# A two-layer decoder on one core: earlier token loads, a two-bank output projection, copies on ScalarE, and halves that take turns

## The diff under test

- First loads: the token loads of the first four units follow eleven small loads at once. `Wo` is rearranged by six transfers in HBM and six loads, in place of 48 small loads. Weights that only second parts use come ahead of the first second part. The bucket is cleared after the first two setup copies, from a zeroed tile in runs of `CLEAR` (1888) elements in place of 128. Setup scratch moves from the first slot's `big` to tiles of late weights.
- Output projection: a token tile's result has a bank of its own, and matmuls alternate between the banks.
- Copies: values (`projv`), the key half of the bucket transposes (`hashT`) and `w_k` are copied by ScalarE in place of VectorE.
- GpSimd adds the output projection's bias and `lnx_b`; the gain of `L_X` is folded into two VectorE instructions.
- The query-side position bias is added by VectorE on the way to the maximum, in place of four matmuls a unit.
- The order of units: twenty first parts, then second and first parts in turn. `ORDER` and `BANKS` are new throughout.

```diff
+LEAD = 4
+CLEAR = max(f for f in range(1, E1 * F + 1) if BUCKET // P * D % f == 0)
 def jobs():
-    units = [("a", n) for n in range(UNITS)] + [("b", n) for n in range(UNITS)]
+    a, b = ([(kind, n) for n in range(UNITS)] for kind in "ab")
+    head = UNITS // HALVES + LEAD
+    units = a[:head] + [x for pair in zip(b, a[head:]) for x in pair] + b[len(a[head:]):]
     yield from (Job(kind, n, k % SLOTS, k // SLOTS) for k, (kind, n) in enumerate(units))
...
-WIDTH = dict(scores=4, scoresT=4, w_scores=4, hash=2, hashT=2, pv=2, t_hidden=2, w_ctx=2, g_out=3, shift=0)
+WIDTH = dict(scores=4, scoresT=4, w_scores=4, hash=2, hashT=2, pv=2, out=2, t_hidden=2, w_ctx=2, g_out=3, shift=0)
...
# sync
-            sp.wait_ge(sem["setup"], N_SETUP)
-            for dst, src in loads1:
-                sp.dma_start(dst, src).then_inc(sem["weights"], 16)
-            for dst, src in loads:
-                sp.dma_start(dst, src).then_inc(sem["weights"], 16)
+            for dst, src in by_half:
+                sp.dma_start(dst, src).then_inc(sem["wo_out"], 16)
...
-            for s, i, job in STEPS_OF["sp"]:
+            for k, (s, i, job) in enumerate(STEPS_OF["sp"]):
+                if k == SLOTS:
+                    later_weights()
+                if (s, i, job) == FIRST_B["sp"]:
+                    weights_of_b()
                 step(At(sp, sem, place, s, i, job), s, i, job)
...
# scalar: the clear, now after the two setup copies
-            for h in range(HALVES):
-                act.dma_start(bucket[h * BUCKET:(h + 1) * BUCKET].rearrange("(t p) d -> p t d", p=P),
-                              zeros[:].unsqueeze(1).to_broadcast((P, BUCKET // P, D))).then_inc(sem["cleared", h], 16)
             act.wait_ge(sem["setup_pe"], 1)
             activate(embT[:, 0:127], bank(0)[:, 0:127], ACT.Copy).then_inc(sem["setup_act"], 1)
             act.wait_ge(sem["setup_pe"], 2)
             activate(tabT[:, 0:127], bank(1)[0:H, 0:127], ACT.Copy).then_inc(sem["setup_act"], 1)
+            for h in range(HALVES):
+                rows_of = bucket[h * BUCKET:(h + 1) * BUCKET].rearrange("(p t) d -> p (t d)", p=P)
+                act.dma_start(rows_of.rearrange("p (k f) -> p k f", f=CLEAR),
+                              cleared[:, 0:CLEAR].unsqueeze(1).to_broadcast((P, BUCKET // P * D // CLEAR, CLEAR)))\
+                   .then_inc(sem["cleared", h], 16)
...
# vector: the query-side bias
                 if s == "scores":
...
+                    if i == 2:
+
+                        with_bias = probs[u].rearrange("p t f -> p (t f)").rearrange("p (j x k) -> p j x k", j=4, k=S)
+                        for t in range(TU):
+                            x = slice(QUAD * t, QUAD * (t + 1))
+                            m = dve.tensor_tensor(with_bias[:, :, x, :], sc[:, :, x, :],
+                                                  bias[:].rearrange("p (j x) k -> p j x k", j=4), ALU.add)
+                        follow(u, m)
+                        sc = with_bias
                     done(dve.tensor_reduce(smax[u][:].rearrange("p (j x) -> p j x", j=4)[:, :, 0:8], sc, AX.X, ALU.max),
                          "smax")
...
# tensor
-                    if i == 2:
-                        for j in (0, 2, 1, 3):
-                            r = slice(S * (j // 2), S * (j // 2 + 1))
-                            mm(bank(b0 + j).rearrange("p (t f) -> p t f", t=TU), ident2[r, :],
-                               biasQ[r, j % 2, :].unsqueeze(1).broadcast_to((S, TU, QUAD * S)), start=True, stop=False,
-                               skip_group_check=True)
...
                 if s == "out":
                     at.wait_ge("aT")
...
-                    b = take(at, 1)
+                    b = take(at, 2)
                     free(at, b, "res")
-                    for t in range(TU):
+                    free(at, b + 1, "res")
+
+                    for flip_t in range(TU):
                         for h in range(2):
                             for bb in range(2):
+                                t = bb ^ flip_t
                                 r = slice(S * bb, S * (bb + 1))
-                                m = mm(bank(b)[r, tile(t)], aT[u][r, P * t + S * h:P * t + S * (h + 1)],
+                                m = mm(bank(b + t)[r, 0:D], aT[u][r, P * t + S * h:P * t + S * (h + 1)],
                                        wo[i][r, h, :], start=(h == 0), stop=(h == 1))
```

More of the change, by code:

```diff
@@ L84 @@
        "t_out w_q w_k w_v w_scores w_ctx w_out g_hidden g_out",
-    act="stats xT proj hash hashT maxT shift headsT m_hidden choose t_x t_hidden w_q w_v w_shift w_ctx g_hidden",
-    dve="stats norm projv hash b_scale hashT scores pv out m_out choose rank tiles t_hidden t_out mix gateT w_k w_v "
+    act="stats xT proj projv hash hashT maxT shift headsT m_hidden choose t_x t_hidden w_q w_k w_v w_shift w_ctx g_hidden",
+    dve="stats norm hash b_scale scores pv out m_out choose rank tiles t_hidden t_out mix gateT w_v "
         "w_shift w_scale w_ctx w_out g_out",
-    pool="proj b_scale maxT out scatter gather w_scale",
+    pool="norm proj b_scale maxT out scatter gather w_scale w_out",
 )
@@ L96, in takes_part @@
         return i == 0
+    if engine == "pool" and s == "norm":
+        return i in (L_O1, L_O3)
     if s == "w_v":
@@ L150 @@
[L150 to L167, removed]
@@ L215 @@
[L215 removed]
+    sp=("01230123001212012330301102213320031102213320031102213354200545434415514412245453454534455345145145454455145435"
+        "34545445534541514545445514543534545454534541514502133003220211133002202311001220323003101222133454500454455345"
+        "45045454455445225445544552454545454455004455445544054544455114545454545522555233100032221110003332221110003332"
+        "221110003332221032"),
@@ new lines @@
+    pool=("01200310122331020120312012312001200131312031022001230213113302230123001332031101200301221312103323022123003130"
+        "32110120030122131210332302212300313032110120031022113021332321213211332131311313331313313113131131331313313113"
+        "13113313130210302320113210022302310330201320123123130003122112301002301232311123000132210201313023120221300101"
+        "31223302003011312323231002013330322002031122200021000222033232200102131310003220213121220021011313030022032331"
+        "312122002101131303002203233131212200210113130300220323313121220020332232"),
+)
@@ L247 @@
     "wc_ps": ("w_ctx", 1, "pe"), "wc_a": ("w_ctx", 1, "act"), "wc_v": ("w_ctx", 1, "dve"),
-    "wo_ps": ("w_out", 1, "pe"), "wo": ("w_out", 1, "dve"),
+    "wo_ps": ("w_out", 1, "pe"), "wo": ("w_out", 1, "dve"), "wo_b": ("w_out", 1, "pool"),
     "g_ps": ("g_hidden", 1, "pe"), "g_h": ("g_hidden", 2, "act"), "g2_ps": ("g_out", 1, "pe"),
     "g_base": ("g_out", 1, "dve"), "g_prod": ("g_out", 2, "dve"),
-    "ln_mv": ("stats", 1, "dve"), "ln_log": ("stats", 1, "act"), "ln_guess": ("stats", 1, "act"),
-    "ln_out": ("norm", 1, "dve"), "xT_ps": ("xT", 1, "pe"), "xT": ("xT", 1, "act"),
+    "ln_mv": ("stats", 1, "dve"), "ln_log": ("stats", 1, "act"), "ln_guess": ("stats", 1, "act"), "ln_out": ("norm", 1, "dve"), "ln_b": ("norm", 1, "pool"), "xT_ps": ("xT", 1, "pe"), "xT": ("xT", 1, "act"),
 }
 SLOT_SIGNALS = ("step", "x_in", "ctx_in", "saved", "scattered", "gathered", "tile_in", "out_done")
-OTHER = ("setup", "setup_pe", "setup_v", "setup_act", "weights0", "weights", "b1_out", "bias_dup")
+OTHER = ("setup", "setup_pe", "setup_v", "setup_act", "weights0", "weights", "weights_b", "wo_out", "b1_out", "bias_dup")
 def sequence(engine):
@@ L343, in decoder_kernel @@
         epsc = sb("epsc", [P, 2])
-        biasQ, biasT = sb("biasQ", [P, 2, QUAD * S]), sb("biasT", [P, 2, QUAD * S])
+        bias, biasT = sb("bias", [P, H, S]), sb("biasT", [P, 2, QUAD * S])
         pos, gate = sb("pos", [P, UNITS * TU], U32), sb("gate", [P, UNITS * TU])
@@ L366, in decoder_kernel @@
         lnlog, rstd = slots("lnlog", [P, TU]), slots("rstd", [P, TU, 4])
-        hbm, hbr = (slots(n, [P, TU, 2 * H]) for n in ("hbm", "hbr"))
+        hbm, hbr = ([x[:, :, 2 * H * k:2 * H * (k + 1)] for x in xn] for k in range(2))
         hbs = hbm
@@ L407, in decoder_kernel @@
         bucket = nc.dram_tensor("bucket", (HALVES * BUCKET, D), F32, kind="Internal").ap()
+        wo_kept = nc.dram_tensor("wo_kept", (3, 2, S, P), F32, kind="Internal").ap()
         b1_kept = nc.dram_tensor("b1_kept", (E0, P, FC), F32, kind="Internal").ap()
-        emb, embT, tabT = big[0][:, 0:P], big[0][:, P:2 * P], big[0][0:H, 2 * P:3 * P]
-        bias0 = big[0][0:S, 1024:2048].rearrange("p (h k) -> p h k", h=H)
-        bias0T = big[0][0:S, 2048:3072].rearrange("p (h k) -> p h k", h=H)
-        whash_raw = big[0][:, 512:512 + 2 * NBK].rearrange("p (n k) -> p n k", n=2)
-        wo_raw = [big[0][:, 3072 + P * k:3200 + P * k] for k in range(2)]
-        vbias = [big[0][:, 3328 + P * k:3456 + P * k] for k in range(2)]
-        e_b1, b1T = big[0][0:E0, 3584:3584 + F], big[0][:, 640:640 + E0 * FC].rearrange("p (e c) -> p e c", e=E0)
```

(94 more changed lines are left out.)

203 lines of the change are left out of this document (103 added, 100 removed).

## What the kernel has to compute

```python
# x, ctx: (128, 64, 128) float32; 16 heads of 8; LN = layer norm over the last axis
def L0_attn(x):                    # pre-norm attention whose logits get an affinity term, then an MLP
    y = LN(x); q, k, v = y@Wq, y@Wk, y@Wv
    qb, kb = softmax(q@Whq), softmax(k@Whk)              # 32 buckets a head
    a = softmax(q@k.T / sqrt(8) + 0.1 * qb@kb.T)
    x = (a@v)@Wo + x
    return x + relu(LN(x)@W1 + b1)@W2 + b2
x = LN(x + L0_attn(x))
x = LN(x + attention(x, ctx, ctx))                       # 16 heads of 8, biases
x = LN(x + top1_of_8_experts(x))                         # 128 -> 512 -> 128, relu, times the gate
x = LN(x + causal_attention(x, relative_position_bias))  # 16 heads of 8
x = LN(x + LN(x + attention_softmax_over_heads(x, ctx))) # 16 heads of 64, softmax over axis=1
x = LN(x + top2_of_4_experts(x))                         # dense, gelu
```

## Baseline

| | |
|---|---|
| median of 3 runs | 3529.3 us (3528.72 to 3531.51) |
| the profiled execution, its span | 3542.53 us, 3540.8 us |
| TensorE (PE) busy | 3000.2 us, 85% |
| VectorE (DVE) busy | 2421.2 us, 68% |
| ScalarE (ACT) busy | 1391.6 us, 39% |
| GpSimd (POOL) busy | 838.8 us, 24% |
| mean granted TensorE clock | 0.899 of full speed |

### Profiler output for the unedited kernel

The page is one execution under the profiler, slowest core; times in us unless marked ns, Lnnn a source line. Parts: engine busy times, 40 slices in busy tenths (PEclk is TensorE's granted clock), DMA queues, the critical chain, the costliest instruction groups (busy, mean ns, idle before and its releaser), DMA issues.

```text
span 3540.8 us, 115935 instructions
## 1 busy us (share of the span) xinstructions
PE 3000.2 (85%) x50377; PEld 2391.6 (68%) x50377; DVE 2421.2 (68%) x6249; ACT 1391.6 (39%) x3032; POOL 838.8 (24%) x637
## 2 busy tenths in 40 slices
PE   0687888788787788878888898999999999999997
PEld 0475666566566666666667777787777777777776
DVE  0648686777765656656666666777877777777775
ACT  0233333333333333323244454454455445544443
POOL 0323333433332223322311111111221122112210
PEclk9987888878887878888898999999999999999998
DMA  9800000000111211111022222200000000000000
GB/s 288 236 7 19 11 14 13 16 13 14 49 46 47 58 53 46 43 52 31 19 63 61 58 57 63 63 17 14 14 9 12 14 13 10 12 14 14 10 9 6
DMA packets 231264, 142.68 MB, mean 40 GB/s; under 512 B 25181, under 2 KB 217440, under 8 KB 230760
## 3 DMA queue, kind: packets, MB, share of 16 engines
q1 hardware_dynamic: 151112, 88.19, 8.9%
q10 hardware_dynamic: 75552, 38.67, 3.7%
q0 software_dynamic: 4096, 8.40, 0.8%
HBM read 78.55 MB, written 56.38 MB: 38 GB/s over the span
## 4 chain that ended last, share of the span: by engine, by line
PE 54%; DVE 22%; SPq 8%; DMA 6%; issue 5%; ACT 4%; POOL 0%; DVEq 0%; POOLq 0%
PE ps L1226 6%; PE ps L1323 6%; PE ps L1378 6%; DMA tb<-in_e_b 4%; PE ps L1369 3%; PE ps L1343 3%; PE ps L1328 3%; DVE smax L1019 2%; PE ps L1394 2%; DMA bucket<-tx 2%; PE ps L1247 2%; PE ps L1188 2%; PE ps L1255 2%; PE ps L1129 2%; PE ps L1210 2%
## 5 line engine op out<-in xcount | busy, mean ns | idle before, releaser
L617 POOL TENSOR_TENSOR big<-kT,qmask 128x1024 f32<-128x1024 f32 x96 | 182.3, 1899 | 1207.7 <-ACT kT L689 1082.0
L1226 PEld LDWEIGHTS ps<-vz,big 64*64 64x64 f32 x12288 | 249.1, 169 | 61.5 <-issue 58.9
L1226 PE MATMUL ps<-vz,big 64*64 64x9 f32 x12288 | 258.9, 221 | 23.0 <-issue 16.6
L883 DVE TENSOR_REDUCE smax<-ps 128x32 f32<-128x2048 f32 x96 | 219.0, 2284 | 51.7 <-PE ps L1163 38.2
L1394 PE MATMUL ps<-g_w,big 128*128 128x128 f32 x2048 | 246.9, 283 | 0.0
L1394 PEld LDWEIGHTS ps<-g_w,big 128*128 128x128 f32 x2048 | 240.8, 198 | 4.3 <-issue 0.9
L1378 PE MATMUL ps<-xT,g_w 128*128 128x256 f32 x1024 | 242.7, 385 | 0.0
L707 ACT ACTIVATE big<-ps 128x1024 f32<-128x1024 f32 x192 | 185.9, 1020 | 129.6 <-PE ps L1210 128.9
L631 POOL TENSOR_TENSOR big<-big,dmask 128x512 f32<-128x512 f32 x96 | 100.2, 1044 | 558.0 <-ACT big L702 557.8
L746 ACT ACTIVATE big<-ps,cols 128x256 f32<-128x256 f32 x512 | 205.6, 478 | 26.1 <-PE ps L1378 23.3
L1378 PEld LDWEIGHTS ps<-xT,g_w 128*128 128x128 f32 x1024 | 187.9, 191 | 25.7 <-issue 3.6
(11 more groups left out here) (239 smaller groups left out, 7153.3 us busy)
## 6 DMA issues: line engine op xcount, KB each, us to landing
tw<-in_e_w SPq DMA_DIRECT2D x156, 256.0 KB, 3.1
bucket<-zeros ACTq DMA_DIRECT2D x2, 18880.0 KB, 109.1
tx<-bucket SPq DMA_DIRECT2D x78, 64.0 KB, 1.9
tb<-in_e_b SPq DMA_DIRECT2D x78, 64.0 KB, 3.2
bucket<-tx SPq DMA_DIRECT2D x78, 64.0 KB, 1.6
xb<-in_x SPq DMA_DIRECT2D x32, 128.0 KB
big<-in_ctxT SPq DMA_DIRECT2D x32, 128.0 KB, 2.1
x_kept<-xa SPq DMA_DIRECT2D x32, 128.0 KB, 1.8
```

What stands on the lines that cost most here:

```text
L617: done(pool.tensor_tensor(kexp[u], kT[u][:].unsqueeze(1).broadcast_to((P, QUAD, UT)), mask, ALU.mult), "kexp")
L883: done(dve.tensor_reduce(smax[u][:].rearrange("p (j x) -> p j x", j=4)[:, :, 0:8], sc, AX.X, ALU.max), "smax")
L1226: m = mm(bank(b + bb)[S * h:S * (h + 1), f], probs[u][r, t, S * (2 * c + h):S * (2 * c + h + 1)], vz[u][r, t, 2 * c + h, :], start=True, s ...
```

## Forecast, written ahead of the run

The prediction took TensorE to bound the kernel over most of its span. Its gains, 65 + 60 + 20 + 30 + 45 = 220 us off 3529.3, gave 3310 us, range 3215 to 3425.

## On the chip

Change in run time: +3.3%.

The changed kernel takes 3650.7 us (median of 4, 3638.54 to 3656.75) against 3530.41 us before on the same chip: a ratio of 1.0331, 95% interval 1.0299 to 1.0364. It is slower by 3.3%. The profiled execution has a span of 3655.0 us.

A forecast was written before the change was run, and what follows sets the result against it.

The forecast's parts named there:

- The early start: At the kernel's start: first tokens load ahead of most weights and the bucket is cleared later in larger pieces, 65 us off.
- The bias off TensorE: Mostly in second parts: 68.4 us of query-side bias matmuls leave TensorE for a VectorE addition, counted as 60 us gained.
- The copies on ScalarE: In the first parts: VectorE's lighter load, with 84.0 us of key copies going to ScalarE, put at 30 us gained.
- Two banks for the output projection: In the output projection, 113.6 us of TensorE: its two tiles in two banks, estimated 20 us less.
- Taking turns: Where twelve first parts share the machine with second parts: gaps filled and a higher clock, worth an estimated 45 us.
- The way to the other side: Beside expert tiles: two slots, expert waits double (153 us more), first parts' other gaps grow two thirds, about 3550 us; slower 0.05.

## Looking back

### Why the prediction was wrong

The forecast was 3310 us, a sum of five gains on TensorE's side; the kernel takes 3650.7 us, 3.3% more than before.

**The main cause** is two things together: the new order of units, with the fixed step order that goes with it, and the work moved onto VectorE and ScalarE, which in the old order made TensorE wait longer for VectorE's copies and VectorE for ScalarE's short steps. With both undone and the early start kept, the kernel took 3508.0 us, a ratio to the kernel before of 0.9872 where the changed kernel has 1.0331. Either part undone alone left a loss: 1.0239 with the old order of units (and the projection in one bank), 1.0283 with only the position bias back on TensorE. In the old order the moved work costs 3.7% (0.9872 to 1.0239). With that work moved, the new order costs 0.9% more, and with the bias left on TensorE 2.2% (1.0065 to 1.0283, or 71 us). The copies were not put back in the new order, so how the 4.6% divides between the two is not shown.

In the changed kernel the loss sits in the middle. Cut at equal work, it is 25 us ahead after sixteen first parts, loses 141 us while sixteen first parts, 78 expert tiles and sixteen second parts run (1984 against 1843 us), and is about level over the last sixteen second parts (791 against 793). By an estimate from the pace of the kernel before (43.7 us a first part, 50.6 a second), 88 of these 141 us are lost where seven first parts and nine second parts take turns (849 against 761 us), with TensorE busy for 86% at a granted clock of 0.88; before, after its tiles, it was busy for 97% at 1.00 (411.99 of 426 us). Some 54 us more are lost where seven second parts run beside the second 39 tiles (574 against 520 us).

**The early start**, counted as 65 us: right in kind and somewhat too large. With the old order and the old homes of bias and copies it gave 47 us at the end (3508.0 against 3554.7 us on the same chip), GpSimd's additions included. In the changed kernel 25 us of it were left at the sixteenth first part (880 against 905 us). The new step order is a reason the forecast had no term for: with the copies moved and the bias on TensorE, on one chip, the sixteenth first part ended at 887 us in the new order and at 839 in the old one, before any unit takes turns; with the old code and one bank in both orders it ended at 945 and at 905.

**The bias off TensorE**, counted as a gain of 60 us because it took 68.4 us of matmuls out of a stretch 96% busy: this step failed, and in the old order its sign was wrong. With the bias back on TensorE the kernel in the old order got faster, from 1.0239 to 1.0065 of the kernel before; in the new order it went from 1.0331 to 1.0283, where the intervals overlap and a gain of 60 us is ruled out. Busy time of TensorE was taken as the limit, but each unit also has a chain through VectorE. In the old order, with two additions of 1.2 us in that chain, TensorE's wait for a later copy of VectorE was 4.0 us a unit instead of 2.0, and the granted clock in the second parts was 0.95 instead of 0.98.

**The copies on ScalarE**, taken as free room on VectorE: in the old order, with them moved and the bias on TensorE, the ratio is 1.0065, without the move 0.9872, so the move cost 1.9% (a second part took 53.1 us; before the change it took 50.6). VectorE was busy for 101 us less (2294 against 2395) but waited longer for ScalarE's short steps in the norms (88.5 us in 900 us, against 27.8 in the kernel before). The moved copies stood where VectorE's had stood in the step order, so the price is that of the move with these places. The 30 us for the first parts was too much: with the copies moved the sixteenth first part ends 16 us sooner (839 against 855 us, on two chips that differ by 0.35%).

**Two banks for the output projection**, 20 us: nothing of it in the busy time, 112.3 us against 113.6. It was not run alone.

**Taking turns**, 45 us of gaps filled and a higher clock: this step failed, and its sign was wrong. The forecast averaged two stretches, as if a first part beside a second part took on the latter's busy share. The measured cost of the new order is 71 us with the copies moved and the bias on TensorE: 48 in the first sixteen first parts and 81 in the middle, less 50 gained in the last second parts. The clock went the other way, for both kinds of part: 0.80 against 0.82 in first parts by themselves (350 to 880 us after, 350 to 1000 before), 0.96 against 0.98 in the last sixteen second parts. From the mean granted clock, time at the lower level (1.2 GHz) is twice the shortfall: 0.101 x 2 x 3540.8 = 715 us before, 0.130 x 2 x 3655.0 = 950 us after, and the matmuls that both kernels share took 103 us longer (34.6 more busy, 68.4 of bias gone). The Trainium skill, page "TensorE: Matmul & The Clock Gate", section "Terms", puts the penalty at the throttled time times the share of clock lost. By that rule the 235 us more would cost some 118 us, an estimate; the trace is near it, with its 103 us of added busy time.

**The way to the other side** was named half right. It saw that two slots would have to fill the time beside the tiles. It priced that as doubled waits for expert loads. In all these went from 152.7 to 142.4 us: beside first parts they fell from 114.7 to 73.7 us, and only beside second parts did they nearly double, from 37.9 to 68.7. The 3550 us that it gave were 100 us too few, and it had neither the step order nor the moved work in it.

**What stays open.** In the old order the last sixteen second parts took 837 us with the copies moved and the bias on TensorE; in the new order, on the same chip and with that code but for the two banks, 787. So part of what the moved work costs in the old order belongs to step strings that were not made for it, and no strings made for the changed code with the old sequence of units were tried. Nor was the changed code run with turns and other step strings, so taking turns is not separated from the strings and banks that come with it. The new order lost in all four pairs of runs: 0.9% with the bias on VectorE and 2.2% with it on TensorE, 82 us with the expert tiles left out, the two banks included in these three; 7.6% with the old code and one bank. The sign is the same, the size is not.

### What to carry to other kernels

A unit that waits for a barrier still holds its slot: count the units that can run in each stretch, not the slots, before interleaving two kinds of work around it. Without expert tiles in the program, nine first parts took 481 us where five of them had two slots, and 421 us on four. Here, taking work from an engine that was 96% busy did not pay, because the work's new home was on a chain that the busiest engine waits for. Look at what each wait of the in-order engines there ends with, and at how much slack it has. With a fixed step order on every engine, price a moved operation together with its place in that order, and undo single parts on the chip before believing their sum.

### What was not expected

- Removing 68.4 us of matmuls left TensorE busier (3034.8 against 3000.2 us), as the clock's mean fell from 0.899 to 0.870. In second parts small waits went with a lower clock: with waits of 4.0 and 1.5 us in each 56 us unit the granted clock was 0.95, with waits of 2.0 us and some shorter ones in each 53 us it was 0.98, and in the kernel before, with none over 1.1 us, it was 1.00.
- The old code in the new order took 1.0759 of its time although the engines had the same matmuls, VectorE and GpSimd instructions, and ScalarE was even busy for less (1342.1 against 1391.6 us): the order of units and steps, with its banks, is worth 7.6% there.
- The new step order cost 48 us before anything takes turns: the sixteenth first part ended at 887 us in place of 839 on the same chip, with the same code but for the projection's banks.
- The 78 expert tiles, whose matmuls are 208.8 us busy in the groups of the trace before (30.2, 94.3 and 84.3), cost 266 us of the old order's time with the moved work.
